# Five engine programs of a three-layer attention and mixture-of-experts kernel, in a new order

**Profile.** How to read it: one execution, slowest core, us unless ns; L and a number is a source line. 1 busy time by engine, 2 the same in 40 slices (tenths; PEclk the granted TensorE clock), 3 DMA queues, 4 the chain that set the end, 5 groups by cost and what they waited for, 6 DMA issues and landing times.

```text
span 268.5 us, 6287 instructions; the slowest of 8 cores (261.8 to 268.5 us)
## 1 busy us (share of the span) xinstructions
PE 233.9 (87%) x1977; PEld 177.7 (66%) x1977; DVE 212.1 (79%) x661; ACT 160.2 (60%) x559; POOL 113.7 (42%) x165
## 2 busy tenths in 40 slices
...
GB/s 121 260 43 57 226 122 184 130 6 54 150 155 90 182 161 156 187 203 234 205 197 79 124 133 150 214 161 162 115 124 0 2 0 43 0 2 2 1 2 40
DMA packets 37152, 30.08 MB, mean 112 GB/s; under 512 B 2944, under 2 KB 35968, under 8 KB 36992
## 3 DMA queue, kind: packets, MB, share of 16 engines
...
## 4 chain that ended last, share of the span: by engine, by line
PE 61%; DVE 17%; ACT 9%; issue 8%; DMA 2%; POOL 1%; SPq 1%; DVEq 0%; ACTq 0%
PE bank L789 15%; PE bank L810 14%; PE bank L618 6%; PE bank L716 5%; PE bank L645 4%; PE bank L727 3%; PE bank L707 3%; PE bank L742 3%; DVE qk_parts L1066 3%; PE bank L690 3%; ACT probs L896 2%; DMA vals_lo<-qk_parts 2%; ACT probs L894 2%; DVE t L1158 2%; PE bank L679 2%
## 5 line engine op out<-in xcount | busy, mean ns | idle before, releaser
L1158 DVE SCALAR_TENSOR_TENSOR t<-bank,gate,t 128x256 f32<-128x256 f32 x124 | 52.1, 477 | 1.4 <-PE bank L810 0.7
L810 PE MATMUL bank<-vals_hi,ctxT 128*128 128x256 f16 x256 | 49.1, 273 | 0.1
L952 ACT ACTIVATE ctxT<-bank 128x512 f16<-128x512 f32 x32 | 19.1, 596 | 45.5 <-PE bank L810 23.2
L896 ACT ACTIVATE probs<-bank,neg_max 128x128 f32<-128x128 f32 x96 | 33.9, 368 | 8.9 <-DVE neg_max L1081 7.4
L810 PE MATMUL bank<-vals_lo,ctxT 128*128 128x256 f16 x128 | 34.9, 273 | 0.0
L507 POOL TENSOR_TENSOR var<-mean_var,eps 128x1 f32<-128x1 f32 x28 | 6.6, 237 | 65.8 <-DVE mean_var L989 65.6
L1145 DVE SCALAR_TENSOR_TENSOR ctxT<-bank,ctxT 128x512 f16<-128x512 f32 x32 | 22.0, 688 | 9.2 <-ACT ctxT L952 9.1
L810 PEld LDWEIGHTS bank<-vals_hi,ctxT 128*128 128x128 f16 x256 | 25.1, 98 | 4.9 <-issue 1.4
L716 PE MATMUL bank<-shape_constants,probs 128*128 128x128 f32 x160 | 25.8, 287 | 2.3 <-ACT probs L894 1.3
L789 PE MATMUL bank<-x2T_hi,keys_hi 128*128 128x256 f16 x128 | 24.9, 277 | 1.8 <-DVE ctxT L1145 1.2
L894 ACT ACTIVATE probs<-rel_shifted,neg_max 128x128 f32<-128x128 f32 x64 | 24.7, 392 | 0.8 <-PE bank L716 0.6
...
## 6 DMA issues: line engine op xcount, KB each, us to landing
...
```

Source lines behind the costliest of these rows:

```text
L810: ins = nc.tensor.matmul(banks[bank][:, t * D:(t + 1) * D], hT[q % 2][hp][:, j * width + t * P:j * width + (t + 1) * P], vals[vp][:, e, :] ...
L896: ins = nc.scalar.activation(pr[:, k % 2, i, :], banks[score_bank(k)][:, i * S:(i + 1) * S], ACT.Exp, bias=nmax[:, k % 2, i:i + 1], accum_ ...
L952: nc.scalar.activation(hT[q % 2][0], banks[hidden_bank(q)][:], ACT.Relu).then_inc(h_hi, 1)
L1158: nc.vector.scalar_tensor_tensor(acc[:, b], part, own, acc[:, b], ALU.mult, ALU.add).then_inc(y_added, 1)
```

**Starting point.**

| | us |
|---|---|
| median of 3 runs (lowest to highest) | 275.91 (270.41 to 290.48) |
| the profiled execution's own time | 270.4 |
| span of its slowest core, number 3 | 268.5 |
| spans of the 8 cores | 261.8 to 268.5 |
| PE busy (share of the span) | 233.9 (87%) |
| DVE busy | 212.1 (79%) |
| ACT busy | 160.2 (60%) |
| POOL busy | 113.7 (42%) |

**Computes.**

```python
# x, ctx: (32, 128, 256); cut: tanh gates, layer norms and biases are left to the names
x = x + tanh(g_xattn[0]) * cross_attention(x, ctx)            # 16 heads of 16, softmax over 128 keys
x = x + tanh(g_ffn[0]) * (ragged_attention(x))                # 8 heads of 32, token slice e uses the first 256 / 2**e features
x = x + tanh(g_xattn[1]) * (x_normed * decayed_sums(ctx * ctx))   # r_t = 0.9 r_(t-1) + ctx_t**2
# the last layer, on src = layernorm(x)
q, k, v = src_normed @ wq, src_normed @ wk, src_normed @ wv
att = softmax((q k^T + shift(q (pe @ wp)^T)) * scale)         # relative positions, 16 heads of 16
src = src + (att v) @ wo
x2 = layernorm(src)
sel = sigmoid(x2 @ sel_w); gate = the 4 largest of 32, others 0
moe = sum over e of gate[e] * (relu(x2 @ keys[e]) @ values[e])    # 32 experts, 256 -> 128 -> 256
x = x + tanh(g_ffn[1]) * (src + moe)    # up to the layer's own norms
```

**Modification.** The five lists of ORDER are replaced by other lists of the same stages. No stage is added, dropped or altered, and no buffer, bank or semaphore changes. Most neighbouring stages change places somewhere. The title of the change says that the order was found with VectorE's passes between SBUF operands taken as held back by GpSimd's long instructions. The lines below are those that the prediction speaks of, and a few beside them; a line of the diff is whole where it is shown.

```diff
--- before.py
+++ after.py
@@ -141,85 +141,85 @@
 ORDER = dict(
     sp="""
-        place:0.0 fetch:0.0 place:0.1,1.0 stage:0.0 fetch:1.0 place:1.1 fetch:2.0 place:2.0,2.1 fetch:3.0 stage:1.0 place:3.0,3.1 stage:2.0 fetch:4.0
...
+        place:0.0 fetch:0.0 place:0.1 stage:0.0 place:1.0 fetch:1.0 place:1.1,2.0 stage:1.0 fetch:2.0 place:2.1 fetch:3.0 place:3.0,3.1 stage:2.0
...
     pool="""
...
-        scale:9.0,9.1 rstd:11.0 split_low:7.0,7.1,8.0 rstd:8.3 scale:10.0 split_low:8.1,9.0 rstd:11.1,9.3,11.2 scale:10.1,11.0,11.1,12.0,12.1
...
+        bias:6.0,7.0 scale:7.0 split_low:6.0 rstd:10.0 split_low:6.1 scale:7.1,8.0 rstd:10.1 split_low:7.0 scale:8.1 rstd:10.2 split_low:7.1 rstd:11.0
+        scale:9.0,9.1 split_low:8.0,8.1,9.0 rstd:11.1,8.3 split_low:9.1 scale:10.0 rstd:9.3,11.2 scale:10.1 split_low:10.0 scale:11.0 split_low:10.1,11.0
...
     pe="""
...
-        logits:8.0 stack:10.3 scores:10.0 expert_T:9.0 rel:10.3 input_T:11.0 logits:9.0 hidden:0.0 rel:10.4,10.5 qk:11.0 rel:10.6 hidden:1.0 outputs:0.0
-        stack:11.0 outputs:0.1 hidden:2.0 rel:10.7 outputs:1.0 scores:10.1 outputs:1.1 hidden:3.0 outputs:2.0 stack:11.1 outputs:2.1 hidden:4.0 outputs:3.0
...
+        rel:10.1 stack:10.2 rel:10.2 expert_T:9.0 stack:10.3 rel:10.3 scores:10.0 logits:9.0 input_T:11.0 hidden:0.0 rel:10.4 qk:11.0 rel:10.5 hidden:1.0
+        rel:10.6 outputs:0.0,0.1 rel:10.7 hidden:2.0 outputs:1.0,1.1 stack:11.0 hidden:3.0 rel:11.0 stack:11.1 scores:10.1 outputs:2.0 rel:11.1 outputs:2.1
...
     act="""
...
-        stack_copy:10.3 expert_copy:9.0 rel_copy:10.3 router_exp:9.0 input_copy:11.0 rel_copy:10.4 split_high:10.0,10.1 hid_high:0.0 rel_copy:10.5 high:11.0
-        split_high:11.0 hid_high:1.0 split_high:11.1 stack_copy:11.0 rel_copy:10.6 hid_high:2.0 split_high:12.0 rel_copy:10.7 split_high:12.1 hid_high:3.0
...
+        rel_copy:10.2 expert_copy:9.0 stack_copy:10.3 rel_copy:10.3 input_copy:11.0 hid_high:0.0 rel_copy:10.4 router_exp:9.0 split_high:10.0,10.1
+        rel_copy:10.5 hid_high:1.0 rel_copy:10.6 high:11.0 split_high:11.0 hid_high:2.0 rel_copy:10.7 stack_copy:11.0 split_high:11.1 hid_high:3.0
...
     dve="""
...
-        copy_pT:9.3 source:8.0 low:10.0 heads:9.0 norm:11.1 update:9.0 norm:11.2 source:9.0 expert_low:8.0 norm:11.3 expert_low:9.0 choose:8.0,9.0 hid_low:0.0
...
+        source:8.0 copy_pT:9.3 low:10.0 heads:9.0 norm:11.2 update:9.0 expert_low:8.0 source:9.0 choose:8.0 norm:11.3 expert_low:9.0 hid_low:0.0 choose:9.0
...
```

More of the change, by code:

```diff
@@ L143 @@
     sp="""
-        place:0.0 fetch:0.0 place:0.1,1.0 stage:0.0 fetch:1.0 place:1.1 fetch:2.0 place:2.0,2.1 fetch:3.0 stage:1.0 place:3.0,3.1 stage:2.0 fetch:4.0
-        place:4.0 stage:3.0 place:5.0 stage:4.0,5.0 fetch:5.0,6.0 place:6.0 stage:6.0 pos_store:0.0 stage:7.0 place:7.0 pos_load:0.0 stage:8.0,9.0
-        rel_store:8.0,8.1 rel_load:8.0,8.1 rel_store:8.2,8.3 rel_load:8.2 rel_store:9.0 rel_load:8.3 rel_store:9.1 rel_load:9.0 rel_store:9.2 rel_load:9.1
-        rel_store:9.3 rel_load:9.2,9.3 stage:10.0,11.0,12.0 rel_store:10.0 rel_load:10.0 rel_store:10.1,10.2 stage:13.0 rel_load:10.1 rel_store:10.3
@@ L148 @@
-        rel_load:10.2 stage:14.0 rel_load:10.3 rel_store:11.0,11.1 rel_load:11.0 rel_store:11.2 rel_load:11.1,11.2 rel_store:11.3 rel_load:11.3 stage:15.0""",
-    pool="""
[L150 to L154, removed]
-        scale:9.0,9.1 rstd:11.0 split_low:7.0,7.1,8.0 rstd:8.3 scale:10.0 split_low:8.1,9.0 rstd:11.1,9.3,11.2 scale:10.1,11.0,11.1,12.0,12.1
-        split_low:9.1,10.0,10.1 scale:13.0,13.1 split_low:11.0,11.1 scale:14.0 split_low:12.0 scale:14.1 split_low:12.1,13.0,13.1 rstd:10.3 scale:15.0
-        split_low:14.0 scale:15.1 split_low:14.1,15.0 rstd:11.3 split_low:15.1""",
@@ L158 @@
-    pe="""
[L159 to L171, removed]
-        logits:8.0 stack:10.3 scores:10.0 expert_T:9.0 rel:10.3 input_T:11.0 logits:9.0 hidden:0.0 rel:10.4,10.5 qk:11.0 rel:10.6 hidden:1.0 outputs:0.0
-        stack:11.0 outputs:0.1 hidden:2.0 rel:10.7 outputs:1.0 scores:10.1 outputs:1.1 hidden:3.0 outputs:2.0 stack:11.1 outputs:2.1 hidden:4.0 outputs:3.0
[L174 to L183, removed]
@@ L184 @@
-    act="""
[L185 to L192, removed]
-        stack_copy:9.2 rel_copy:9.4 exp:8.2 rel_copy:9.5 stack_copy:9.3 copy_pT:8.0 rel_copy:9.6 exp:8.3 rel_copy:9.7 split_high:7.0,7.1 exp:9.0
-        inverse_copy:8.0 split_high:8.0 copy_pT:9.0 exp:9.1 split_high:8.1 input_copy:10.0 exp:9.2,9.3 high:10.0 split_high:9.0 inverse_copy:9.0
-        split_high:9.1 expert_copy:8.0 stack_copy:10.0 rel_copy:10.0 stack_copy:10.1 rel_copy:10.1 stack_copy:10.2 router_exp:8.0 rel_copy:10.2
-        stack_copy:10.3 expert_copy:9.0 rel_copy:10.3 router_exp:9.0 input_copy:11.0 rel_copy:10.4 split_high:10.0,10.1 hid_high:0.0 rel_copy:10.5 high:11.0
-        split_high:11.0 hid_high:1.0 split_high:11.1 stack_copy:11.0 rel_copy:10.6 hid_high:2.0 split_high:12.0 rel_copy:10.7 split_high:12.1 hid_high:3.0
-        exp:10.0 stack_copy:11.1 split_high:13.0 hid_high:4.0 rel_copy:11.0 stack_copy:11.2 hid_high:5.0 rel_copy:11.1,11.2 copy_pT:10.0 rel_copy:11.3
-        exp:10.1 rel_copy:11.4 hid_high:6.0 exp:10.2 rel_copy:11.5 split_high:13.1 hid_high:7.0 exp:10.3,11.0 hid_high:8.0 rel_copy:11.6 split_high:14.0
-        rel_copy:11.7 stack_copy:11.3 hid_high:9.0 exp:11.1 hid_high:10.0 inverse_copy:10.0 copy_pT:11.0 exp:11.2 hid_high:11.0 split_high:14.1 exp:11.3
-        hid_high:12.0 split_high:15.0 inverse_copy:11.0 hid_high:13.0,14.0 expert_copy:10.0,11.0 hid_high:15.0 router_exp:10.0 split_high:15.1 hid_high:16.0
-        router_exp:11.0 hid_high:17.0,18.0,19.0,20.0,21.0,22.0,23.0,24.0,25.0,26.0,27.0,28.0,29.0,30.0,31.0""",
@@ L203 @@
-    dve="""
-        norm:0.0,0.1 scale_queries:0.0 norm:1.0,2.0,1.1 low:0.0 norm:2.1,3.0,3.1 low:1.0 max:0.0 constants:0.0 max:0.1 low:2.0 max:0.2 copy_pT:0.0 copy_v:0.0
-        max:0.3,1.0 copy_pT:0.2 inverses:0.0 max:1.1 copy_pT:0.3 low:3.0 copy_pT:1.0 max:1.2 heads:0.0 max:1.3 copy_v:1.0 update:0.0 copy_pT:1.2 max:2.0
-        norm:4.0 max:2.1 inverses:1.0 norm:4.1 max:2.2 norm:4.2 copy_pT:1.3 copy_v:2.0 copy_pT:2.0 heads:1.0 max:2.3 update:1.0 norm:5.0 inverses:2.0 max:3.0
-        norm:5.1 copy_pT:2.2 norm:5.2 max:3.1 copy_pT:2.3 low:4.0 heads:2.0 copy_pT:3.0 copy_v:3.0 max:3.2 update:2.0 norm:6.0 max:3.3 norm:6.1 low:5.0
-        max:4.0 copy_pT:3.2 inverses:3.0 norm:6.2 copy_pT:3.3 max:4.1 copy_v:4.0 heads:3.0 max:5.0,5.1 update:3.0 norm:7.0 copy_pT:4.1 inverses:4.0 norm:7.1
-        heads:4.0 low:6.0 norm:7.2 pos_low:0.0 update:4.0 norm:8.0 copy_pT:5.1 copy_v:5.0 norm:8.1 inverses:5.0 max:6.0 norm:8.2 low:7.0 norm:8.3 heads:5.0
-        copy_v:6.0 max:6.1 update:5.0 norm:9.0 low:8.0 max:7.0 copy_pT:6.1 norm:9.1,9.2 copy_v:7.0 inverses:6.0 max:7.1 norm:9.3 copy_v:8.0 inverses:7.0
-        heads:6.0 low:9.0 max:8.0 copy_pT:7.1 max:8.1 update:6.0 heads:7.0 norm:10.0 max:8.2 norm:10.1 update:7.0 norm:10.2 copy_pT:8.1 max:8.3 copy_v:9.0
-        max:9.0 inverses:8.0 norm:10.3 copy_pT:8.2 max:9.1 copy_pT:8.3 norm:11.0 heads:8.0 max:9.2 copy_pT:9.1 max:9.3 update:8.0 copy_pT:9.2 inverses:9.0
-        copy_pT:9.3 source:8.0 low:10.0 heads:9.0 norm:11.1 update:9.0 norm:11.2 source:9.0 expert_low:8.0 norm:11.3 expert_low:9.0 choose:8.0,9.0 hid_low:0.0
-        low:11.0 max:10.0 hid_low:1.0 added:0.0,0.1 hid_low:2.0 added:1.0,1.1 hid_low:3.0 added:2.0,2.1 max:10.1 hid_low:4.0 added:3.0,3.1 hid_low:5.0
-        added:4.0 max:10.2 added:4.1,5.0 max:10.3 hid_low:6.0 copy_pT:10.1 added:5.1 copy_v:10.0 added:6.0 hid_low:7.0 max:11.0 added:6.1,7.0 copy_pT:10.2
-        hid_low:8.0 max:11.1 added:7.1 inverses:10.0 hid_low:9.0 added:8.0 max:11.2 copy_pT:10.3 added:8.1 hid_low:10.0 added:9.0 heads:10.0 copy_v:11.0
-        max:11.3 added:9.1 copy_pT:11.1 added:10.0 hid_low:11.0 update:10.0 inverses:11.0 copy_pT:11.2 hid_low:12.0 added:10.1 copy_pT:11.3 added:11.0
-        source:10.0 heads:11.0 added:11.1 hid_low:13.0 added:12.0,12.1 update:11.0 hid_low:14.0 added:13.0 source:11.0 expert_low:10.0 added:13.1,14.0
-        expert_low:11.0 hid_low:15.0 added:14.1 choose:10.0 hid_low:16.0 added:15.0,15.1 hid_low:17.0 choose:11.0 hid_low:18.0 added:16.0,16.1 hid_low:19.0
-        added:17.0,17.1,18.0 hid_low:20.0 added:18.1,19.0 hid_low:21.0 added:19.1,20.0,20.1 hid_low:22.0 added:21.0 hid_low:23.0 added:21.1,22.0 hid_low:24.0
-        added:22.1 hid_low:25.0 added:23.0,23.1,24.0 hid_low:26.0 added:24.1,25.0 hid_low:27.0 added:25.1,26.0,26.1 hid_low:28.0 added:27.0,27.1 hid_low:29.0
-        added:28.0,28.1,29.0 hid_low:30.0 added:29.1 hid_low:31.0 added:30.0,30.1,31.0,31.1""",
@@ new lines @@
+        place:0.0 fetch:0.0 place:0.1 stage:0.0 place:1.0 fetch:1.0 place:1.1,2.0 stage:1.0 fetch:2.0 place:2.1 fetch:3.0 place:3.0,3.1 stage:2.0
+        fetch:4.0,5.0 place:4.0 stage:3.0,4.0 place:5.0 stage:5.0,6.0,7.0 fetch:6.0 place:6.0 pos_store:0.0 pos_load:0.0 place:7.0 stage:8.0,9.0
```

(57 more changed lines are left out.)

19 lines of the change are left out of this document (added).

**Estimate beforehand.** No engine bounds the whole span: a chain hops between engines up to about 170 us, and TensorE is nearly filled behind 200 us. From 270.4 us, minus 1.5, minus 2, minus 1, plus 1 gave 267.0 us, range 261.5 to 273.5 us.

**Effect.** The kernel now needs 4.6% less time.

| | before | after |
|---|---|---|
| median of 4 runs (lowest to highest), us | 274.27 (270.41 to 290.48) | 258.93 (257.82 to 260.92) |
| ratio of undisturbed runs, 95% interval | 1 | 0.9544 (0.9422 to 0.9666) |
| spans of the 8 cores, us | 261.8 to 268.5 | 252.4 to 257.4 |

A forecast was written before the change was run, and what follows sets the result against it.

The forecast's parts named there:

- What bounds the kernel: Whole span: no engine bounds it; behind 200 us TensorE is busy 63.7 of 68.5 us, so only earlier idle time pays.
- The start, 1.5 us by SyncE's queue: Near the start: three expert weight loads issued before the second batch's first key placement, in queue waiting time, save about 1.5 us.
- The router, 2 us: At the router: first gate choice before last input split, second behind low part, high part freed from weight splits: about 2 us.
- its way to a slower end: Weight loads stretch the 5.10 us landing, passes meet GpSimd's elsewhere: 4 us new waits, near 274 us; slower by over 2%: 0.16.
- The other held passes, 1 us: Elsewhere in the kernel: moving other held passes and waits should give about 1 us more.
- The 1 us that it set against this for new waits: No place named: new waits made by the new order take about 1 us back.

**Why the prediction was right in direction and too small in size.**

**The main cause.** The kernel became 4.6% faster (ratio 0.9544, 0.9422 to 0.9666) from two things, the first worth a third to a half of it. First, fewer of VectorE's passes between SBUF tiles lie under GpSimd's expert passes (the scalings and low splits of the expert weights), which make them longer: VectorE's time held fell from 17.8 to 6.7 us. So the engines meet at more than semaphores. With each of those GpSimd passes replaced by a pair of power passes on one column, about as long together and holding next to nothing, the old order fell from 270.49 to 264.47 us and the new one only from 258.93 to 256.95 us, so avoided holds are worth some 4 us of the 12 by these times, and 6 by the traces (the last expert chunk began 12.0 us earlier in the new order, and 6.1 us earlier when both are freed). Second, with the holds out of both, the new order is still about 7 us ahead by the times (0.9772 and 0.9509 of the old order's time) and 6.1 us by the traces: 2.5 us of that arises before the first ragged step, 2.5 us between the first two expert chunks and 0.9 us behind them. The instructions are the same, so this part comes from who waits for whom, and from a lower clock in the old order's first expert chunk; which of the moves bring it was not isolated.

**What bounds the kernel: right.** The prediction said that the experts' stretch at the end is filled with work and moves as a whole, and that only idle time ahead of it can be won. The last expert chunk began 12.0 us earlier, the second already 10.7 us.

**The start, 1.5 us by SyncE's queue: the step failed.** The prediction took the issues of the first expert weights, moved ahead of both key placements of the second batch, as moved into idle time of the queue. On six of the eight cores the queue was not idle there; on the core shown it was for 0.9 us. Its issues before (start us, us):

```profile
19.10 2.36 SPq L454 DMA_DIRECT2D vals_hi<-qk_parts  x4
22.36 2.36 SPq L454 DMA_DIRECT2D vals_lo<-qk_parts  x4
24.76 1.08 SPq L433 DMA_DIRECT2D keys_staged<-in_keys  x2
...
26.90 2.37 SPq L454 DMA_DIRECT2D vals_lo<-qk_parts  x4
```

And after:

```profile
20.38 2.35 SPq L454 DMA_DIRECT2D vals_hi<-qk_parts  x4
22.77 1.08 SPq L433 DMA_DIRECT2D keys_staged<-in_keys  x2
...
24.46 2.37 SPq L454 DMA_DIRECT2D vals_lo<-qk_parts  x4
...
27.50 2.36 SPq L454 DMA_DIRECT2D vals_lo<-qk_parts  x4
```

The two cores shown are offset by 1.28 us (19.10 and 20.38), so 27.50 against 26.90 does not compare the orders. As medians of the eight cores the second placement went out at 25.02 us instead of 25.54, 0.5 us earlier where 1.5 was expected, and the first one at 21.93 instead of 20.83. With SyncE's new list alone in the old order, 0.1 us was gained up to the projections of the first ragged step, and the whole kernel took 291.17 us. The new order does gain 2.4 us there, 2.5 us with the holds out of both; that takes the other lists as well, and which of them was not isolated.

**The router, 2 us: the gain came, but not from the step as described.** The prediction moved the first gate choice ahead of the last input split, the second behind the first low part, and the first high part ahead of two weight splits. Between the first and the second expert chunk the new order gained 3.1 us. But this step, made alone in the old order, cost 4.0 us (274.46 against 270.49 us), because the choice and the norm behind it ran under a row of GpSimd's passes; with these replaced it cost nothing, and brought the last expert chunk 0.6 us forward in the traces. The new order gained 2.5 us between the two chunks with the holds out as well, so most of the gain there takes the other lists. The prediction had read the held pass, 1.07 us beside 0.24 us, and did not ask what GpSimd would be doing at the new place. That passes may meet GpSimd's elsewhere it named only as its way to a slower end, and that is what this step showed by itself.

**The other held passes, 1 us: mis-sized, and the largest error.** The prediction gave 1 us for all other held passes and waits together. Between step 4, the first ragged one, and step 8, the first relative one, alone the new order gained 4.9 us, and the old order gained 5.6 us in the same stretch when freed of holds; freed, the two orders differ by only 0.3 us there. VectorE's time held went from 17.8 to 6.7 us. The mechanism stood in the rows that the prediction read at the router; its price elsewhere was guessed instead of counted. The 1 us that it set against this for new waits has an answer in the trace (2.0 us of the lead are lost between the projections of step 9 and step 10), but does not change the picture. In sum 267.0 us was forecast from 270.4, a gain of 3.4 us, and 258.93 us was measured, below the stated range of 261.5 to 273.5 us. The direction was right, but neither of the two priced places paid as described; the gain came mostly from the term that was guessed and from moves that were not priced.

**What a page adds.** The rows show that norms begun under an expert pass took 1.09 us (in the old order) and 1.19 us (with the router's step alone), and that a copy out of PSUM took 683 ns in both kernels. The Trainium skill, "SBUF — State Buffer", section "Who interferes with whom", has VectorE and GpSimd take turns at a shared pair of ports, where the later instruction "fully blocks", for copies and scalar operations of VectorE in a fast mode, and for those with two operands in SBUF against a GpSimd instruction that reads SBUF. This case's trace agrees for the expert passes (1.09 us for a norm beside 1.16 us of GpSimd's pass). By that page of the Trainium skill the one-column power passes should hold too; here a norm begun under one, with 491 ns of the pass to go, took 407 ns (medians of the cores in the new order), so in this the measurement differs from it.
